# Attention block followed by a top-2 expert layer on one core: 36 expert tiles listed early, last routing placed between expert tiles, stores of spare zeros spread

**Profiler page.** How to read it: one execution, slowest core, us unless ns; L and a number is a source line. 1 busy time by engine, 2 the same in 40 slices (tenths; PEclk the granted TensorE clock), 3 DMA queues, 4 the chain that set the end, 5 groups by cost and what they waited for, 6 DMA issues and landing times.

```text
span 1450.2 us, 31420 instructions
## 1 busy us (share of the span) xinstructions
PE 1377.0 (95%) x10480; PEld 1124.7 (78%) x10481; DVE 885.4 (61%) x2193; ACT 556.5 (38%) x967; POOL 472.5 (33%) x334
## 2 busy tenths in 40 slices
PE   6979999999999999999999999773999999999997
PEld 5868888888888888888888888552878888888886
DVE  5447676586676765765766666668455555555553
ACT  4435455364454553544645535442111111111110
POOL 2011222323322323233223222322265444544544
PEclk9999999999999999999999999976999999999999
DMA  6866756757667676576676765776699888888986
GB/s 228 261 200 182 224 158 217 215 167 245 200 189 219 179 217 200 174 239 197 183 227 189 209 201 148 237 255 213 124 177 185 167 164 163 167 163 157 173 159 82
DMA packets 208283, 277.46 MB, mean 191 GB/s; under 512 B 15920, under 2 KB 114608, under 8 KB 205616
## 3 DMA queue, kind: packets, MB, share of 16 engines
q1 hardware_dynamic: 178496, 206.51, 49.7%
q0 software_dynamic: 29680, 69.48, 22.4%
HBM read 133.01 MB, written 142.93 MB: 190 GB/s over the span
## 4 chain that ended last, share of the span: by engine, by line
PE 89%; issue 3%; SPq 2%; DMA 2%; DVE 2%; ACT 1%; POOL 1%; POOLq 0%; DVEq 0%; ACTq 0%
PE p_pr L1151 34%; PE p_ex_fo L1462 26%; PE p_gp L1200 12%; PE p_sc L1167 4%; PE p_ex_tp L1445 4%; PE p_pv L1185 4%; PE p_gp L1133 2%; PE p_gp L1213 2%; PE p_sc L1228 1%; DMA q_scratch<-s_outs 1%; POOL xs_scratch L714 1%; SPq L422 1%; SPq L496 0%; SPq L376 0%; DMA s_xin<-x 0%
## 5 line engine op out<-in xcount | busy, mean ns | idle before, releaser
L1151 PE MATMUL p_pr<-s_xT,s_w_split 128*128 128x512 f32 x2304 | 550.0, 395 | 8.1 <-ACT s_outs L529 7.8
L1151 PEld LDWEIGHTS p_pr<-s_xT,s_w_split 128*128 128x128 f32 x2304 | 429.0, 189 | 102.3 <-ACT s_outs L529 8.1
L1462 PE MATMUL p_ex_fo<-s_w_hi,s_ex_xT 128*128 x1080 | 371.4, 405 | 1.9 <-DVE s_ex_xT L1411 1.5
L1386 POOL DMA_INDIRECT out<-s_ex_y,s_row_of x135 | 210.2, 1557 | 241.8 <-DMA out<-s_ex_y,s_row_of 99.1
L1462 PEld LDWEIGHTS p_ex_fo<-s_w_hi,s_ex_xT 128*128 128x128 f32 x1080 | 203.7, 189 | 43.8 <-issue 2.4
L1399 ACT CAST s_ex_xT<-p_ex_tp 128x512 fp32r<-128x512 f32 x135 | 79.3, 587 | 366.8 <-PE p_ex_tp L1445 366.8
L689 POOL TENSOR_TENSOR s_wts<-s_wts,s_total 128x1024 f32<-128x1024 f32 x32 | 75.6, 2362 | 443.0 <-DVE s_total L783 443.0
L1462 PE MATMUL p_ex_fo<-s_w_lo,s_ex_xT 128*128 x540 | 211.8, 392 | 0.0
L1427 DVE TENSOR_SCALAR s_ex_y<-p_ex_fo,s_weight 128x512 f32<-128x512 f32 x135 | 101.4, 751 | 163.2 <-PE p_ex_fo L1462 144.1
L714 POOL DMA_INDIRECT xs_scratch<-s_xn,s_slot x128 | 128.1, 1001 | 203.0 <-DVE s_slot L915 161.5
L1200 PE MATMUL p_gp<-s_wo,s_a_split 128*128 128x512 f32 x768 | 184.7, 397 | 3.8 <-DVE s_x L814 3.1
(11 more groups left out here) (136 smaller groups left out, 1403.5 us busy)
## 6 DMA issues: line engine op xcount, KB each, us to landing
s_ex_x<-xs_scratch SPq DMA_DIRECT2D x135, 260.0 KB, 2.9
s_xin<-x SPq DMA_DIRECT2D x16, 1024.0 KB, 6.3
q_scratch<-s_outs SPq DMA_DIRECT2D x64, 256.0 KB, 4.9
s_q<-q_scratch SPq DMA_DIRECT2D x64, 256.0 KB, 4.5
k_scratch<-s_outs SPq DMA_DIRECT2D x64, 256.0 KB, 4.1
s_kdi<-k_scratch SPq DMA_DIRECT2D x64, 256.0 KB
v_scratch<-s_outs SPq DMA_DIRECT2D x64, 256.0 KB, 3.5
s_v<-v_scratch SPq DMA_DIRECT2D x64, 256.0 KB, 4.5
```

The lines of the kernel that those rows point to most:

```text
L1151: mm = pe.matmul(pr[:, o % 2, :], w_split[:, sp_, w, c, f:f + P], xT[:, mp, c, :], start=(n == 0), stop=(n == 3 * C - 1))
L1386: pool.indirect_dma_start(out, bass.IndirectOffsetOnAxis(row_of[:, r:r + 1].bitcast(U32), 0), yout[:, r % U, :], None, compute_op=ALU.add) ...
L1462: mm = pe.matmul(fo[:, r % U, :], xT[:, r % U, s_, c, :], w.rearrange("p e m -> p (e m)"), start=(k == 0), stop=(k == 3 * C - 1))
```

**Old kernel.**

| what | value |
|---|---|
| time, median of 3 runs | 1450.83 us (1447.4 to 1453.06) |
| the profiled execution, its own time | 1451.99 us |
| its span in the profile | 1450.2 us |
| TensorE busy | 1377.0 us, 95% of the span |
| VectorE busy | 885.4 us, 61% |
| ScalarE / GpSimd busy | 556.5 us, 38% / 472.5 us, 33% |
| chain of work that ended last, TensorE's share | 89% |
| mean DMA rate | 191 GB/s |

**Computes.**

```python
def proj(W, b):
    y = jnp.einsum('nse,fe->nsf', x, W) + b
    return y.reshape(n, s, h, d).transpose(0, 2, 1, 3)
scores = jnp.einsum('nqhd,nkhd->nhqk', Q, K) * scale
out = jnp.einsum('nhql,nlhd->nqhd', softmax(scores), V).reshape(n, s, e)
attn = jnp.einsum('nse,fe->nsf', out, Wo) + bo
x = x + attn(layernorm(x))

# feed-forward: T = layernorm(x)
gate = softmax(T @ Wg)                       # 8 experts
top_val, top_idx = top_k(gate, 2)
top_w = top_val / (sum(top_val) + 1e-09)
x = x + sum_k top_w[k] * (T @ We[top_idx[k]])
```

**Change tried.** Tables are made twice. Part 0 is made during block 15, from the counts of blocks 0 to 14: it counts only full tiles and lists the first 36 (`EARLY`). Part 1 lists the other 99 later. TensorE goes from the last output projection of block 15 straight to the early tiles; the routing of block 15, its second table, its eight indirect DMAs and the eight padding stores stand between expert tiles, by the functions `between`. The rings of the expert stage change: 3 PSUM buffers in place of 4, 6 buffers of x in place of 8, a loop body of 12 tiles in place of 8. The zeros of the spare rows are stored in four parts of 1 MB, at the ends of iterations 3 to 6, and not in iteration -1, where only the narrow columns remain.

```diff
-EU = 4
+PR_RING, Y_RING, X_RING, BODY = 3, 4, 6, 12
+EARLY = 3 * BODY
+EARLY_UPPERS = 5
...
         def store_spares():
...
-            sp.dma_start(out[TOK:TOK + SPARE_TILES * P, :].rearrange("(i p) e -> p i e", p=P), zeros).then_inc(spare0_out, 16)
-            sp.dma_start(spare_xs[:, :, 0:E], zeros).then_inc(spare0_out, 16)
...
+        def clear_spares(n):
+            zeros = kdi[0:D, 1:2, :, :].rearrange("p a h t -> p (a h t)").rearrange("p (k e) -> p k e", e=E)
+            tensor, first = ((xs, NE * CAP), (out, TOK))[n // 2]
+            half = SPARE_TILES // 2
+            for i in range(half * (n % 2), half * (n % 2) + half):
+                tile = tensor[first + i * P:first + (i + 1) * P, 0:E]
+                sp.dma_start(tile.rearrange("(p k) e -> p k e", k=P // D), zeros).then_inc(cleared, 16)
...
+            if b in (3, 4, 5, 6):
+                clear_spares(b - 3)
...
 (VectorE, block 15)
-            lower_a(b, 1)
-            add(b, 0, 0)
-            add(b, 0, 1)
-            statistics2(b, 0)
-            statistics2(b, 1)
+            dve.wait_ge(v4_done, NB * NU)
+            dve.memset(mem.spare[:, :], 0.0).then_inc(spare_set, 1)
...
+            make_tables(0)
+            lower_a(b, 1)
+            add(b, 0, 0)
+            add(b, 0, 1)
+            lower_expert(0)
+            lower_expert(1)
+            add(b, 1, 0)
+            lower_expert(2)
+            add(b, 1, 1)
...
 (SyncE, ahead of the expert tiles)
-        for r in range(UE):
-            load_x(0, r)
+        for r in range(X_RING - 1):
+            load_x(0, r)
+        for e in range(6, NE):
+            steps["load_expert"](e)
+        sp.wait_ge(mixed["op_ready"], 2 * NU * NB)
+        load_x(0, X_RING - 1)
+        steps["store_x1"](LAST, 1)
+        (between: eight store_pad at tiles 14 to 21, then the waits for padded, x1_out and listed)
...
 (GpSimd: dispatch_one(LAST, t, k) behind each of tiles 11 to 18)
...
 (ScalarE: experts 5 to 7 behind tile 2, root2 behind 3, keep_chunk behind 5 to 8, exponentials behind 10)
...
 (VectorE)
+        def between(s, r):
+            if s == 0 and r == 0:
+                steps["normalise_last"]()
+            if s == 0 and r == 1:
+                steps["apply2"](LAST)
+            if s == 0 and r == 7:
+                steps["score_experts"](LAST)
+            if s == 0 and r == 8:
+                steps["choose"](LAST)
+            if s == 0 and r == 10:
+                steps["place_last"]()
+            if s == 0 and r == 11:
+                steps["make_tables"](1)
+
+        for r in range(PR_RING):
             split(0, r)
-        for e in range(mixed["LOWERED"], NE):
-            lower_weight(e)
-        tiles(dve, tile)
+        for e in range(3, NE):
+            steps["lower_expert"](e)
+        tiles(dve, tile, between)
...
 (TensorE)
+        def between(s, r):
+            if s == 0 and 3 <= r < 3 + C:
+                steps["transpose2"](LAST, r - 3)
+            if s == 0 and 4 <= r < 4 + C:
+                steps["logits"](LAST + 1, LAST, r - 4)
+            if s == 0 and r == 10:
+                steps["count_chosen"](LAST)
```

More of the change, by code:

```diff
@@ L354, in mixing_stage @@
     tb = sem("tb")
+    steps = {}
     def known(b):
@@ L439, in iteration @@
                 sp.wait_ge(listed, 16 * TPB * TOPK * (NB - 1))
-                for e in range(6, NE):
-                    load_expert(e)
+                sp.wait_ge(tb, T_STEPS[0])
             if not projects:
@@ L490, in _ @@
         iteration(-1)
-        for b in range(NB + 1):
+        for b in range(NB):
             iteration(b)
[L493 to L502, removed]
+        sp.wait_ge(spare0_out, 16)
+        sp.wait_ge(cleared, 16 * 2 * SPARE_TILES)
+        steps["load_expert"], steps["store_x1"], steps["store_pad"] = load_expert, store_x1, store_pad
     @block.scalar
@@ L641, in final_iteration @@
             upper_a(b, 1)
[L642 to L651, removed]
+            for e in range(1, EARLY_UPPERS):
                 upper_expert(e)
@@ L678, in _ @@
                 root1(1)
-        blocks(act, lambda b, *does: last_iteration(NB - 1) if known(b) and b == NB else iteration(b, *does))
+        blocks(act, iteration)
+        steps["upper_expert"], steps["root2"], steps["keep_chunk"] = upper_expert, root2, keep_chunk
+        steps["gate_exponentials"] = gate_exponentials
     @block.gpsimd
@@ L700, in put, with dispatch_one @@
             pool.tensor_copy(diag[on, :, NC - 1, :], wtsT[on]).then_inc(diag_pool, 1)
-        def dispatch(r):
[L703 to L707, removed]
+        def dispatch_one(r, t, k):
+            if t == 0 and k == 0:
+                pool.wait_ge(pl, r * P_STEPS + P_STEPS)
+                if not known(r):
+                    carry_wait(pool, carried)
+            pool.indirect_dma_start(
+                xs, bass.IndirectOffsetOnAxis(slot[:, t, k:k + 1], 0), xn2[:, t, :], None).then_inc(listed, 16)
+        def dispatch(r):
+            pool.wait_ge(diag_pool, r * NU + 2 * NU)
             if not known(r):
@@ L713, in dispatch @@
                 for k in range(TOPK):
-                    pool.indirect_dma_start(
-                        xs, bass.IndirectOffsetOnAxis(slot[:, t, k:k + 1], 0), xn2[:, t, :], None).then_inc(listed, 16)
+                    dispatch_one(r, t, k)
         def iteration(b, projects, routes, normalises):
[L718 to L722, removed]
+            weights(b, 0)
+            put(b, 0)
+            weights(b, 1)
+            put(b, 1)
             if routes:
@@ L915, in find_places, with make_tables @@
             chain.step(dve.tensor_copy(slot[:, :, :], place_f[:, :, :]))
-        def make_tables():
-            n = LATE.of
+        def make_tables(part):
+            lo, hi = ((0, EARLY), (EARLY, E_TILES))[part]
             late = mem.late
[L920 to L925, removed]
+            index = LATE.of(late, "tile")[:, 0:hi - lo]
+            count, more, tiles, upto, end = mem.count, mem.more, mem.tiles, mem.upto, mem.end
+            taken, step = mem.taken, mem.step
+            past, e_of, start, first = (v[:, lo:hi] for v in (mem.past, mem.e_of, mem.start, mem.first))
+            if part == 0:
+                dve.wait_ge(late_in, 16)
+            chain = Chain(dve, tb, part * T_STEPS[0])
+            first_row = CONSTS.of(cst, "first_row")
+            if part == 0:
+                chain.step(dve.memset(taken[:, :], 0.0))
+                chain.step(dve.scalar_tensor_tensor(
+                    count[:, :], base[:, :], float(1 - P), first_row, ALU.add, ALU.subtract))
+            else:
+                chain.step(dve.tensor_tensor(count[:, :], base[:, :], first_row, ALU.subtract))
             chain.wait()
@@ L939, in make_tables @@
             chain.wait()
-            shape = [P, E_TILES, NE]
+            if part == 0:
+                chain.step(dve.tensor_tensor(taken[:, 0:NE], end[:, :], tiles[:, :], ALU.subtract))
+                chain.wait()
+                chain.step(dve.tensor_scalar(taken[:, 0:NE], taken[:, 0:NE], -1.0, float(EARLY), ALU.mult, ALU.add))
+                chain.wait()
+                chain.step(dve.scalar_tensor_tensor(
+                    taken[:, 0:NE], taken[:, 0:NE], 0.0, tiles[:, :], ALU.max, ALU.min))
@@ L960, in make_tables @@
+            chain.step(dve.tensor_scalar(mem.tile_ef[:, lo:hi], e_of, float(NE - 1), None, ALU.min))
             chain.wait()
[L961 to L967, removed]
@@ L1120, in _ @@
         dve.wait_ge(bo_in, 16)
-        blocks(dve, lambda b, *does: last_iteration(NB - 1) if known(b) and b == NB else iteration(b, *does))
+        blocks(dve, iteration)
+        steps["lower_expert"], steps["normalise_last"], steps["apply2"] = lower_expert, normalise_last, apply2
+        steps["score_experts"], steps["choose"], steps["place_last"] = score_experts, choose, place_last
+        steps["make_tables"] = make_tables
     @block.tensor
@@ L1205, in transpose2 @@
         def transpose2(r, c):
-            if c >= 2:
+            last = known(r) and r == NB - 1
+            if last and c >= 1:
+                pe.wait_ge(xT2_done, r * C + c)
+            elif last:
+                pe.wait_ge(added, NB * TPB)
+            elif c >= 2:
                 pe.wait_ge(xT2_done, r * C + c - 1)
@@ L1333, in experts_stage, with early, tiles @@
     y_done = sem("x_y_done")
-    added = [sem(f"x_added{r}") for r in range(U)]
+    added = [sem(f"x_added{r}") for r in range(Y_RING)]
     carried = sem("x_carried")
-    STEPS = E_TILES // UE
+    STEPS = E_TILES // BODY
+    AHEAD = PR_RING - 1
     def exists(s, r, ahead):
-        return not isinstance(s, int) or s * UE + r + ahead < E_TILES
-    def tiles(engine, tile):
-        for r in range(UE):
-            tile(0, r, True)
-        with engine.Fori(1, STEPS - 1) as s:
-            for r in range(UE):
-                tile(s, r, False)
-        for r in range(UE):
-            tile(STEPS - 1, r, False)
-        for r in range(E_TILES % UE):
```

(169 more changed lines are left out.)

170 lines of the change are left out of this document (86 added, 84 removed).

**Predicted.** TensorE was taken to bound the kernel outside two holes. From 1451 us, 18 us net for the early tiles and 7 us for the zeros gave 1426 us; predicted 1427 us, range 1416 to 1438.

**Effect.** The kernel now needs 1.5% less time.

The changed kernel takes 1428.18 us, the median of 4 runs (1427.78 to 1431.23), against 1451.06 us for the kernel before in the same comparison: a ratio of 0.9851 with a 95% interval of 0.9834 to 0.9867, some 23 us less. The profiled execution spans 1426.0 us, with TensorE busy for 96% of it and a mean granted clock of 0.986.

The account below looks back on a forecast made before the run.

Parts of the forecast that it names:

- the early tiles: Hole between last output projection and first expert matmul (41 us): 28 us won, 10 us given back, net 18 us.
- the zeros: A projection's 7.8 us wait for ScalarE, taken to come from 4 MB of zeros; spread, they cost nothing: 7 us won.
- tile 5: Expert tile 5 was put at 996 us, where it stood near 1025 us: 28 us won.
- The first x tiles are there when the projection ends: At the last output projection's end, the first x tiles were claimed ready for TensorE after the change.
- Of this I give back 10 us: Off the 28 us won at tile 5: about 3 us routing matmuls, 4 us second table, 3 us low clock.
- the routing's matmuls: Routing matmuls placed between expert tiles: about 3 us of the 10 us given back.
- the second table: Its 10 us were to exceed the slack of the rings: 4 us of the 10 us given back.
- the low clock: Low TensorE clock in the expert stage: 3 us of the 10 us given back.
- VectorE's backlog ahead of tile 0: VectorE lowers experts 3 to 7 (11 us) before scaling tile 0; tile 3 waits, with 3 PSUM buffers; layer norm follows.
- The first table: Made ahead of the last projection, it costs some 7 us, of which 2 us were expected to show.
- The way to the other side: First dozen tiles VectorE-paced, clock near 0.5; block-15 DMAs starve x ring: 30 us back, 1456 us; slower by over 0.5%: 0.04.

**Why the prediction came out right, and which steps did not.**

The prediction was 1427 us and the measurement 1428.2 us. Of the 18 us forecast for the early tiles and 7 for the zeros, 25 us in all, 22.9 came. That the sum held is in part luck: tile 5 was 18.0 us ahead by the early tiles and not 28, and 2.5 us came back behind it and not 10, so that two misses offset each other.

**The main cause.** The change has two gains, which alone sum to 9.2 + 10.3 = 19.5 of the 22.9 us. The zeros of the spare rows, 4 MB at once in the first iteration, held back a store of projected rows (it was issued at 73.96 us and not at 61.07), so that ScalarE had no free buffer and TensorE stood for 7.8 us. With only these stores spread over four later blocks, the kernel before went from 1450.7 to 1441.5 us, 9.2 us less. The other gain is that expert tiles start before block 15 is routed: with the zeros left in the first iteration, the changed kernel took 1440.4 us against 1450.7, 10.3 us less, and on top of the spread stores it is 1441.5 - 1428.2 = 13.3 us. Between the last output projection and the first expert matmul 40.8 us became 12.2. The smaller rings and the longer loop body of the expert tiles came with it and were not tried apart.

**The zeros: 7 us forecast, 9 measured.** The forecast took the 7.8 us wait of a projection for ScalarE to come from the zeros, and that was right. It counted the wait alone. Some 0.6 us of the wait stays with the stores spread; the low clock behind it (0.91 from 84 to 96 us, 1.00 without the stall) is what the forecast left out, and the whole is 9.2 us. That spreading costs nothing was right too: a lead of 9.4 us behind block 0 was 9.1 us fourteen blocks later.

**"The first x tiles are there when the projection ends": this step failed.** TensorE waited 9.4 us for them. The first table was ready at 948.3 us, 10 us before the projection ended, but the loads also wait for the eight indirect DMAs of block 14, whose rows are in those tiles, and GpSimd had issued the last of them only at 959.5 us. The prediction looked at the table and the projection and never at the queue that writes the rows. That queue was late by a pause of 6.7 us behind its first dispatch, and by 3.9 us of longer dispatches, three that stand in the trace beside the lowerings of experts 0 to 2 that the change puts there (2.80, 1.90 and 2.03 us in place of 0.96). With the first table made from the counts one block older, so that the loads need not wait for block 14, the x wait fell to 2.1 us and the kernel took 1422.9 us. Its lead over the changed kernel was still 6.7 us at tile 5. So tile 5 was not 28 us ahead by this hole but 25.5 - 7.5 = 18.0 us: 6.7 us of the missing 10 is this wait. The rest was not taken apart; by the trace it lies behind the start of tile 3, where TensorE waits for the normalised rows, does routing matmuls and falls to the low clock.

**"Of this I give back 10 us": over-sized, and placed too late.** The forecast took it off the 28 us, behind tile 5, for the routing's matmuls, the second table and the low clock. Most repayment came before tile 5. From tile 5 to tile 36 only 25.5 - 23.0 = 2.5 us came back. The routing's matmuls between the tiles were 2.4 us of it (3 forecast). The second table cost a wait of 1.8 us at tile 15 and not 4 us. What TensorE waits at that tile without the table differs from trace to trace: the first row is the kernel before, the second the same kernel with only the zeros spread.

```profile
1058.49 0.49 PE L1462 MATMUL p_ex_fo<-s_w_hi,s_ex_xT 128*128 x1 [1.52 <-DVE s_ex_xT L1411]
...
1047.01 0.49 PE L1473 MATMUL p_ex_fo<-s_w_hi,s_ex_xT 128*128 x1 [0.15 <-DVE s_ex_xT L1422]
```

So the price of the table is 0.2 to 1.6 us. The low clock that was charged here had fallen at tiles 3 and 4 (0.66 from 985 to 990 us, 0.82 and 0.84 in the next two stretches of 5 us), whose twelve matmuls took 4.2 and 4.4 us in place of 3.0: 2.6 us, where 3 were forecast.

**VectorE's backlog ahead of tile 0: right at tile 3, and only in part behind it.** The forecast had tile 3 wait for the lowering of experts 3 to 7 (11.1 us, measured), and then the layer norm follow. The waits are 3.4 and 2.1 us, and the lead falls from 36.3 us at tile 0 to 25.5 at tile 5. With the five lowerings moved behind tiles 13 to 21, tile 3 started without the wait and the kernel was 4 us ahead there. The wait for the normalised rows stayed (3.0 us), and from tile 3 to tile 5 it took 14.0 us against 14.2 in the changed kernel: what holds TensorE there stayed when the lowering went, and by the trace it is the chain of layer norm and routing. Yet this kernel ended at 1429.5 us: next to a lowering of 2.28 us GpSimd's dispatches took 1.9 to 3.1 us in place of 0.99, and GpSimd had become the engine that paces tiles 12 to 24. With them behind tiles 3 to 9 the kernel took 1426.2 us. This queue is the limit that the forecast did not name. VectorE had also stood idle for 10.3 us, up to 969.6 us, until the first x tile was transposed; whether some of the lowerings fit there was not tried.

**The first table: 2 us expected to show, 1.6 measured** (the lead fell from 9.1 us behind block 14 to 7.5 at the last projection). Against the kernel with only the zeros spread it is 2.3 us.

**The way to the other side** was half clock for a dozen tiles and an x ring (the buffers for the rows of the expert tiles) that runs empty. The clock was back at 1.00 from 1000 us on, within tile 5, and the one long wait for x was the one at the start. GpSimd's dispatches and the padding of block 15 raised the DMA share to 1.05 from 1040 to 1050 us and held up no tile of TensorE.

In the ledger: 9.4 us at the start, less 0.3 up to block 14, less 1.6 for the first table, plus 28.8 from the start of the last projection to tile 0, less 13.3 up to tile 36, is 23.0 us; another 1.1 us is won in small steps over the hundred tiles behind. Which of the smaller loop count and the rest does that was not tried.

**What to carry to other kernels.**

When work is started early, list every producer of its first input, also those whose work used to be long past by then: here the table was ready 10 us early and the rows that it points to were not. Fill the free time of an engine by what it does to its neighbour as well as by its own slack: VectorE had room beside tiles 13 to 21, and using it cost more on GpSimd's queue (4.9 us) than it had won (4.0); the three lowerings put beside block 14's dispatches made the first x rows later in the same way. And a forecast of a moved start has to say at which tile each repayment falls, or the same loss is counted twice or not at all.

**What the runs showed of the hardware.**

An indirect DMA that GpSimd issues beside a VectorE operation on two SBUF tensors is longer on GpSimd: 2.43, 3.07 and 1.90 us against 0.99 beside lowerings of 2.28 us behind tiles 13 to 21, 2.80, 1.90 and 2.03 us against 0.96 at block 14 of the changed kernel, and 3.09, 3.31, 3.67 and 3.26 us against 1.54 for accumulating ones when the lowerings stood between tiles 3 and 9. Here are two of those, and one without a lowering beside it, from the timeline of GpSimd of that kernel.

```profile
1001.39 3.31 POOL L1449 DMA_INDIRECT out<-s_ex_y,s_row_of  x1 [3.70 <-DMA out<-s_ex_y,s_row_of]
1005.17 3.67 POOL L1449 DMA_INDIRECT out<-s_ex_y,s_row_of  x1 [0.47 <-issue]
1009.24 1.54 POOL L1449 DMA_INDIRECT out<-s_ex_y,s_row_of  x1 [0.39 <-issue]
```

The excess, 0.9 to 2.1 us, stays below one lowering each time, and the accumulating DMA at 996.14 us of the same kernel, which began 0.7 us ahead of a lowering, kept its 1.55 us. The Trainium skill, SBUF — State Buffer, section "SBUF: two separate sides", states that VectorE and GpSimd share a pair of ports as an exclusive lock, held for a whole instruction, and counts a VectorE operation with two SBUF inputs among those that take it against a GpSimd operation that reads SBUF. By that rule a GpSimd instruction is put off by at most the VectorE instruction in its way, and these lengths agree.

Behind the first dispatch of block 14 GpSimd pauses for 6.6 to 6.8 us in every kernel here, the one before included, and the profile shows no releaser. Behind blocks 0 to 13 the gap is 0.3 us. Behind the first dispatch of block 15 it is 0.3 us where the block is routed ahead of the expert tiles, and 7.2 us where the dispatches stand between tiles (5.7 us with the lowerings between tiles 3 and 9). At block 14 VectorE was busy for 1.8 of the 6.8 us in the kernel before and for 6.2 of the 6.7 us in the changed one. Its cause stays open; it is part of why block 14's rows were late.

SyncE's DMA queue needed 7.64 us to issue a store of 32 KB right behind 4 MB of stores, and 0.46 us without them. The delay of what came next was in the issue, and not between issue and landing.

TensorE's clock did not answer to each wait alike: behind the wait of 1.8 us at tile 15 the tile took 3.0 us, and behind the 2.5 us of the version with the lowerings between tiles 3 and 9 it took 4.6 us. The 0.7 us more of waiting cost 1.6 us on top.
